# A decoder layer on one core: attention units of half sequences, handled in pairs

## The edit

A unit is now one half of four sequences: with q the group of four, unit 2q holds the positions 0 to 31 of each (early), unit 2q+1 the positions 32 to 63 (late). In self attention an early unit sees 32 keys, so its scores, maximum, shift, exponential, transposes and copies have half the width. The mask covers one triangle of 32 by 32 (early: before the scores; late: behind them, on the second half of the keys). Score matmuls write 32 rows each, eight to a unit in place of four. The values of self attention are laid out by key half, with eight copies of 32 partitions to a part in place of two of 64. Units 2p and 2p+1 form pair p: their weighing is done together in the odd rounds (t = 2p+3), projection, residual, statistics, normalisation and its transposes in the even rounds (t = 2p+4). The residual rows are loaded by DMAs of their own, the output leaves in one DMA per tile, some loads and side products change places, and TensorE opens with five matmuls of zeros in place of three.

```diff
+        def early_keys(u):
+            return u < TILES and u % 2 == 0
+        def halves(u):
+            return 1 if early_keys(u) else 2
+        def weighed(t):
+            p = (t - 3) // 2
+            return p if t % 2 == 1 and 0 <= p < PAIRS else None
+        def projected(t):
+            p = (t - 4) // 2
+            return p if t % 2 == 0 and 0 <= p < PAIRS else None
...
             def scores(t):
-                if t >= 3:
-                    pe.wait_ge(mixed_ready, t - 2)
-                if a == 0 and t > 0:
-                    mask(slot)
-                for b in range(2):
+                if t >= 4 and slot == 0:
+                    pe.wait_ge(mixed_ready, (t - 2) // 2)
+                if a == 0 and t > 0 and slot == 0:
+                    mask(t)
+                for b in range(PB):
...
             def project(t):
-                w = t - 3
-                if 0 <= w < UNITS:
-                    pe.wait_ge(mixed_ready, w + 1)
+                p = projected(t)
+                if p is not None:
+                    pe.wait_ge(mixed_ready, p + 1)
...
             def xn_transpose(t):
-                u = t - 3
-                if u >= 0:
-                    pe.wait_ge(xn_ready, u + 1)
+                p = projected(t)
+                if p is not None:
+                    pe.wait_ge(xn_ready, 2 * (p + 1))
...
-                    nc.tensor.transpose(act_ps[:, 0:P], xn[:, u % 2, :], ident[:]).then_inc(xnT_ready, 1)
+                    for l in range(2):
+                        mm = nc.tensor.transpose(act_ps[:, l * P:(l + 1) * P], xn[:, l, :], ident[:])
+                    mm.then_inc(xnT_ready, 1)
...
             def weigh(t):
-                v = t - 2
-                if 0 <= v < UNITS:
+                p = weighed(t)
+                if p is None:
+                    return
+                pe.wait_ge(probsT_copied, half_count(2 * p + 1))
...
             def residual(t):
+                    nc.vector.tensor_tensor(summed[:], dve_ps[:, 0:2 * D].rearrange("p (l d) -> p l d", l=2),
+                                            res[:, n, 2 * q:2 * q + 2, :], ALU.add).then_inc(summed_ready, 1)
+                    dve.wait_ge(summed_ready, p + 1)
+                    for l in range(2):
+                        nc.vector.bn_stats(stats[:, l, :], summed[:, l, :]).then_inc(stats_ready, 1)
+                    for l in range(2):
+                        dve.wait_ge(stats_ready, 2 * p + l + 1)
+                        nc.vector.bn_aggr(mv[:, l, :], stats[:, l, :]).then_inc(mv_ready, 1)
...
             def mix(t):
+                p = weighed(t)
+                if p is not None:
+                    dve.wait_ge(pv_ready, p + 1)
+                    o = mix_bank(p)
+                    nc.vector.reciprocal(rsum[:], o[:, 2 * P:4 * P]).then_inc(rsum_ready, 1)
+                    dve.wait_ge(rsum_ready, p + 1)
+                    nc.vector.tensor_tensor(mixedT[:].rearrange("p l t -> p (l t)"), o[:, 0:2 * P], rsum[:],
+                                            ALU.mult).then_inc(mixed_ready, 1)
...
+            for p in range(PAIRS):
+                pool.wait_ge(mv_ready, 2 * (p + 1))
+                nc.gpsimd.tensor_scalar(veps[:], mv[:, :, 1], EPS, None, ALU.add).then_inc(veps_ready, 1)
+                nc.gpsimd.tensor_tensor(rstd[:], veps[:], neg_half[:, 0:2], ALU.pow).then_inc(rstd_ready, 1)
+                for l in range(2):
+                    nc.gpsimd.tensor_scalar(xn[:, l, :], summed[:, l, :], mv[:, l, 0:1], rstd[:, l:l + 1],
+                                            ALU.subtract, ALU.mult).then_inc(xn_ready, 1)
```

More of the change, by code:

```diff
@@ L227, in build_decoder_layer, with place, half_count, turned @@
         act_keys = probsT_ps[:, 1, 0:P]
+        def place(u):
+            return u // TILES, u % TILES // 2, u % 2
+        def early_keys(u):
+            return u < TILES and u % 2 == 0
+        def halves(u):
+            return 1 if early_keys(u) else 2
+        def half_count(u):
+            return sum(halves(i) for i in range(u + 1))
+        def weighed(t):
[4 more added lines that the diff above has]
+            return p if t % 2 == 0 and 0 <= p < PAIRS else None
+        def turned(t):
+            return max(0, (t - 3) // 2)
+        def early_values(n, j, kh):
+            part = side[n][2]
+            from_ = slice(j // 2 * SEQ + kh * HK, j // 2 * SEQ + (kh + 1) * HK)
+            dst = vals[j * HK:(j + 1) * HK, part * VPART:(part + 1) * VPART].rearrange("p s (n g) v -> p s n g v", n=2)
+            return (dst[:, :, kh, :, j * HD:(j + 1) * HD],
+                    side_bank(n)[from_, :].rearrange("p (s g j d) -> p s g j d", s=VPART, g=GROUPS, j=2)[:, :, :, j % 2, :])
         def read_count(n):
@@ L291, in _ @@
             sp.dma_start(bc["bo0"][:], sa["bo"].partition_broadcast(P)).then_inc(bo0_in, 16)
+            for i in range(TILES):
+                q, l = i // 2, i % 2
+                sp.dma_start(res[:, 0, i, :], x_half[q, l]).then_inc(rows_in, 16)
+            column("bv1", ca["bv"]).then_inc(bv_in[1], 16)
+            load_w(1, "o")
             def load_expert(i):
                 if i in (2, 3):
-                    sp.wait_ge(res0_ready, 1)
+                    sp.wait_ge(pro_ready, NEXT_T + 1)
                 elif i >= RAW + E:
@@ L375, in side_read @@
                     nc.scalar.copy(srcT[:, a, part * 512 + skip:part * 512 + 512], side_bank(n)[:, skip:]).then_inc(pro_act, 1)
+                elif what == "V" and a == 0:
+                    act.wait_ge(vals_zeroed[part], 1)
+                    for j in range(GH):
+                        for kh in range(2):
+                            ins = nc.scalar.copy(*early_values(n, j, kh))
+                    ins.then_inc(pro_act, 1)
                 elif what == "V":
-                    act.wait_ge(vals_zeroed[part], 1)
-                    if a == 1:
-                        act.wait_ge(pv_ready, (part + 1) * TPC)
+                    act.wait_ge(vals_cleared[part], 3)
                     for par in range(2):
@@ L440, in probsT_copy @@
                 if 0 <= u < UNITS:
+                    a, q, l = place(u)
                     if u >= 2:
[L442 to L446, removed]
+                        act.wait_ge(pv_ready, u // 2)
+                    for half in range(halves(u)):
+                        act.wait_ge(probsT_ready, half_count(u - 1) + half + 1)
+                        if a == 1:
+                            dst = pairT[:, half * 4:half * 4 + 4, l, :]
+                        else:
+                            dst = late_keysT if half else early_keysT[:, :, l, :]
+                        nc.scalar.copy(dst, probsT_ps[:, half, :].rearrange("p (n t) -> p n t", t=P)).then_inc(probsT_copied, 1)
             def side_stage(t):
@@ L627, in scores @@
                     pe.wait_ge(*read_count(side_of(t - 1)))
-                if t >= 3:
-                    pe.wait_ge(mixed_ready, t - 2)
-                if a == 0 and t > 0:
-                    mask(slot)
-                for b in range(2):
+                if t >= 4 and slot == 0:
+                    pe.wait_ge(mixed_ready, (t - 2) // 2)
+                if a == 0 and t > 0 and slot == 0:
+                    mask(t)
+                for b in range(PB):
                     for half in range(2):
                         r = slice(half * SEQ, (half + 1) * SEQ)
[L635 to L638, removed]
+                        cols = scores_ps[b * HK:(b + 1) * HK, slot, half, :]
+                        if a == 1:
+                            cols = cols.rearrange("p (h k) -> p h k", k=SEQ)
+                            keys = keys_bd[r, s % 2, :, q % 2 * PB + b, :]
+                        elif slot == 0:
+                            cols = cols[:, 0:HP * HK].rearrange("p (h k) -> p h k", k=HK)
+                            keys = keys_half[r, s, :, q % 2, 0, b * HK:(b + 1) * HK]
+                        else:
+                            cols = cols.rearrange("p (h l k) -> p h l k", l=2, k=HK)
+                            keys = keys_half[r, s, :, q % 2, :, b * HK:(b + 1) * HK]
+                        mm = nc.tensor.matmul(cols, qT[r, slot, b * HK:(b + 1) * HK], keys,
+                                              start=(a == 1 or slot == 1), stop=(a == 1 or slot == 0), skip_group_check=True)
+                if a == 0 and slot == 1:
+                    mm = mask(t)
                 mm.then_inc(scores_ready, 1)
@@ new lines, in weigh @@
+                if p is None:
+                    return
+                a, q = p // LPAIRS, p % LPAIRS
+                pe.wait_ge(probsT_copied, half_count(2 * p + 1))
+                pe.wait_ge(*read_count(product("V", a, q // 2)))
+                if p == PAIRS - 1:
+                    pe.wait_ge(summed_ready, PAIRS - 1)
+                else:
+                    pe.wait_ge(shifted, t)
+                if p == 0:
+                    pe.wait_ge(ones_set, 8)
+                o = mix_bank(p)
```

(133 more changed lines are left out.)

321 lines of the change are left out of this document (139 added, 182 removed), and 6 rows, old and new, of the table side.

## The program it belongs to

```python
def _attn(q_in, k_in, v_in, wq, bq, wk, bk, wv, bv, wo, bo, causal):
    Q, Kp, V = (q_in @ wq + bq), (k_in @ wk + bk), (v_in @ wv + bv)   # split into 16 heads of 8
    scores = jnp.einsum('bqhd,bkhd->bhqk', Q, Kp) / jnp.sqrt(HD)
    if causal:
        scores = jnp.where(jnp.tril(jnp.ones((Sq, Sk), bool)), scores, -jnp.inf)
    a = jax.nn.softmax(scores, axis=-1)
    return jnp.einsum('bhqk,bkhd->bqhd', a, V).reshape(Bq, Sq, Dm) @ wo + bo
...
x = _layernorm(x + _attn(x, x, x, ..., True), ln1_g, ln1_b)
x = _layernorm(x + _attn(x, ctx, ctx, ..., False), ln2_g, ln2_b)
x = _layernorm(x + _moe(x, router_w, router_b, e_w1, e_b1, e_w2, e_b2), ln3_g, ln3_b)
```

## Baseline

| what | value |
|---|---|
| median time | 186.88 us |
| profiled execution: its own time, its span | 187.54 us, 185.8 us |
| TensorE (PE) busy | 174.4 us, 94% |
| VectorE (DVE) busy | 158.3 us, 85% |
| ScalarE (ACT) busy | 136.4 us, 73% |
| GpSimd (POOL) busy | 95.3 us, 51% |
| mean granted clock of TensorE | 0.996 |
| the chain that ended last | PE 73%, DVE 19%, issue 4% |

### One profiled run, no edit

One profiled execution on the slowest core, in us unless ns is written; L12 is line 12 of the kernel. 1 busy time (PEld: TensorE's weight loads), 2 busy tenths in 40 slices (PEclk: granted clock), 3 DMA queues, 4 the chain that ended last, 5 costly groups with the idle time before them and its releaser, 6 DMA issues.

```text
span 185.8 us, 4770 instructions
## 1 busy us (share of the span) xinstructions
PE 174.4 (94%) x1742; PEld 128.4 (69%) x1742; DVE 158.3 (85%) x306; ACT 136.4 (73%) x243; POOL 95.3 (51%) x140
## 2 busy tenths in 40 slices
PE   6999799999999999998999999999999999999860
PEld 2467466657667656766788888887888888888750
DVE  4487788877998999997999799989988998777784
ACT  3347757878888768869997888879887889888600
POOL 7469999886699468876569999100000200000011
PEclk9999999999999999999999999999999999999998
DMA  4637402116115200221000591000048110000001
GB/s 112 189 55 177 127 4 64 30 30 185 25 44 153 58 4 0 60 63 54 5 0 13 178 288 38 0 0 0 0 120 276 64 45 14 4 0 0 0 0 56
DMA packets 15270, 11.77 MB, mean 63 GB/s; under 512 B 2904, under 2 KB 11904, under 8 KB 15248
## 3 DMA queue, kind: packets, MB, share of 16 engines
q1 hardware_dynamic: 14688, 11.28, 21.3%
q10 hardware_dynamic: 560, 0.20, 0.4%
HBM read 10.39 MB, written 0.56 MB: 59 GB/s over the span
## 4 chain that ended last, share of the span: by engine, by line
PE 73%; DVE 19%; issue 4%; ACT 1%; DMA 1%; DVEq 0%; ACTq 0%
PE probsT_ps L814 16%; PE scores_ps L797 7%; PE scores_ps L799 7%; PE scores_ps L798 7%; PE dve_ps L814 6%; PE scores_ps L635 5%; DVE rsum L965 5%; DVE probs L955 4%; PE probsT_ps L733 4%; PE scores_ps L696 3%; DVE top L942 3%; PE dve_ps L654 2%; PE scores_ps L703 2%; PE act_ps L583 2%; PE scores_ps L565 2%
## 5 line engine op out<-in xcount | busy, mean ns | idle before, releaser
L509 ACT ACTIVATE probs<-scores_ps,bias_cols 128x512 f32<-128x512 f32 x64 | 44.3, 696 | 13.7 <-PE scores_ps L799 11.5
L1051 DVE TENSOR_TENSOR h_lo<-probs,h_hi 128x512 fp32r<-128x512 f32 x64 | 46.2, 760 | 8.0 <-ACT h_hi L501 7.8
L501 ACT CAST h_hi<-probs 128x512 fp32r<-128x512 f32 x64 | 38.1, 625 | 0.0
L1323 POOL TENSOR_TENSOR rstd<-ve,neg_half 128x2 f32<-128x2 f32 (+1 forms) x3 | 2.8, 927 | 63.1 <-DVE ve L1090 63.1
L797 PE MATMUL scores_ps<-y2T_hi,w_hi 128*128 128x512 f32 x64 | 25.8, 404 | 0.0
L798 PE MATMUL scores_ps<-y2T_lo,w_hi 128*128 128x512 f32 x64 | 25.1, 392 | 0.0
L799 PE MATMUL scores_ps<-y2T_hi,w_lo 128*128 128x512 f32 x64 | 25.1, 392 | 0.0
L942 DVE TENSOR_REDUCE top<-scores_ps 128x16 f32<-128x1024 f32 x16 | 19.3, 1208 | 3.8 <-PE scores_ps L635 3.8
L455 ACT ACTIVATE probs<-probs 128x1024 f32<-128x1024 f32 x16 | 16.9, 1059 | 3.7 <-DVE probs L955 2.4
L955 DVE TENSOR_TENSOR probs<-scores_ps,top 128x1024 f32<-128x1024 f32 x16 | 19.4, 1215 | 0.1
L814 PE MATMUL probsT_ps<-h_hi,w_hi 128*128 128x512 f32 (+1 forms) x48 | 18.4, 382 | 0.5 <-DVE h_lo L1051 0.5
(11 more groups left out here) (171 smaller groups left out, 359.2 us busy)
## 6 DMA issues: line engine op xcount, KB each, us to landing
vals<-gates_dram SPq DMA_DIRECT2D x16, 256.0 KB, 5.6
raw_sb<-in_L_xattn_e_w SPq DMA_DIRECT2D x8, 256.0 KB, 3.1
x_sb<-in_L_xattn_e_w SPq DMA_DIRECT2D x8, 256.0 KB, 3.3
ctx_sb<-in_ctx SPq DMA_DIRECT2D x2, 256.0 KB, 6.3
spread<-keysT SPq DMA_DIRECT2D x32, 16.0 KB
x_sb<-in_x SPq DMA_DIRECT2D x1, 256.0 KB, 3.1
out<-x_sb SPq DMA_DIRECT2D x1, 256.0 KB, 2.3
out<-x_sb SPq DMA_DIRECT2D x2, 128.0 KB, 1.9
```

The costliest lines, as they stand in the source:

```text
L501: nc.scalar.copy(h_hi[:, n % (2 * FC), :], h_raw[:, n % 4, :]).then_inc(h_hi_ready, 1)
L509: nc.scalar.activation(h_raw[:, n % 4, :], up_bank(n), ACT.Gelu, bias=bias_cols[:, i:i + 1]).then_inc(gelu_ready, 1)
L1051: nc.vector.tensor_tensor(h_lo[:, slot, :], h_raw[:, n % 4, :], h_hi[:, slot, :].bitcast(F32), ALU.subtract).then_inc(h_lo_ready, 1)
```

## Timing with the edit

The changed kernel takes 220.1 us (median of four, 217.03 to 221.15) against 186.79 us: 1.17 times the time before, 95% interval 1.1555 to 1.1845. The profiled execution took 221.15 us, with a span of 219.4 us against 185.8, so 33.6 us are to be found.

The account below looks back on a forecast made before the run. VectorE sets the attention's pace before; joined pairs were to be bound by a ring of waits. Plus 12 us for six rings, minus 4 in the opening, experts unchanged: plus 8, so 195 us, 187 to 201 in 8 of 10 cases.

Parts of the forecast that it names:

- one ring of waits: In the attention, a joined pair's closed chain of waits through the engines: about 11.2 us, against 9.2 for two rounds.
- plus 12 us in the six pairs of rounds: Between the fourth and last maximum, six rings of waits were to add 12 us.
- minus 4 in the opening: The first three rounds, without mixing and partly halved, were to give back about 4 us.
- the saved work: VectorE's halved maxima and shifts in self attention, and fewer, wider operations: some 6 us saved over the kernel.
- The experts follow unchanged: The experts, behind the attention, were to follow unchanged and add nothing to the time.
- The 0.35 us a pair: Throughout the attention, fewer and wider operations on VectorE were to save about 0.35 us a pair.

## Afterwards

### Why the prediction was wrong

The prediction was 195 us, with a range of 187 to 201; the kernel took 220.1. The direction was right, and so was the length of one ring of waits. The prediction's sum was plus 12 us in the six pairs of rounds between VectorE's fourth and last maximum, minus 4 in the opening and nothing in the experts: plus 8. The traces show plus 17.6, plus 3.7 and plus 12.3. Of the 25.6 us that the sum lacked, the experts are 12.3, the opening 7.7 and the pairs 5.6.

**Main cause.** The change put waits in place of the saved work, at three places, and TensorE paid for some of them twice. First, both units of a pair must be normalised and turned before the odd unit's scores, which closes a ring of waits through all engines: the six pairs took 72.54 us in place of 54.95, and turning the normalised rows one round later in five of them gave back 8 to 10 us of the whole. Second, new loads stand ahead of the context: loading the context first gave back 10 us. Both together gave back 16 to 18 us, down to 202.25, so these two are about half of the loss. Third, the last two units end in one chain at the start of the experts; bringing the last pair forward as well gave back another 2 to 3 us. Filling TensorE's waits with matmuls of zeros, with the waits left in place, gave back 5 to 6 us, so a part of the first two losses is the lower clock behind the waits; these 5 to 6 us are not to be added to the others.

**The ring: right, and too small.** The prediction added residual, GpSimd, transposes and scores, weighing, reciprocal, and shift to 11.2 us a pair. Four of the six pairs took 10.3 to 10.8 (89.07 to 99.77 for the last), and in a late pair each term was within 0.3 us of its size. The sum was the right one: it followed a pair round through four engines rather than adding up busy time. But it was applied to all six pairs alike, as +12 us, and two were worse: the first took 16.5 us and the third 13.6. In the first, the odd unit's scores ran at a granted clock of 0.50 (1.96 us in place of 1.09), and the values' copies, eight pieces on ScalarE for 2.98 us in place of two for 1.17, stood ahead of the queries' copy that the transposes wait for (2.21 us):

```profile
37.38 2.98 ACT L437 COPY vals<-scores_ps 32x256 f32<-32x256 f32 x8 [2.62 <-PE scores_ps L631]
...
40.90 0.66 PE L770 MATMUL act_ps<-ident,xn 128*128 128x128 f32 x2 [2.21 <-ACT qT L461]
41.49 1.96 PE L736 MATMUL scores_ps<-spread,qT 64*32 64x512 f32 x16
```

In the third, the weighing of both units (56.14 to 58.49 us) ran at about half the clock. With zeros in the waits and the clock at 1.00 the two still took 13.8 and 12.0 us, so the clock is about half of what they took beyond a ring, and the rest is not shown by a run.

**The opening: the wrong sign.** The prediction let the first three rounds give back 4 us, since they are partly halved and have no mixing. It had no term for the change's new loads. Eight loads of residual rows took 4.98 us to issue on the one queue, two more followed, and the context was issued 6.9 us later while its transposes were wanted a round earlier. The fourth maximum came 3.7 us late rather than 4 early; with the context first it came at 16.99 us, 6.5 us ahead of the kernel before, so the saving was there and the queue order ate it.

**The clock: left out.** No term stood for it, since the page before shows TensorE at full clock throughout. There TensorE had work in every slice, and the change took that away. After the wait for the context the clock was 0.50 for some 10 us, and again after shorter waits. The Trainium skill, page "TensorE: Matmul & The Clock Gate", Part 1 on the HAM clock gate, says that the gate knows two rates, 1.2 and 2.4 GHz, and follows how busy the engine has lately been. The trace agrees: 0.50 or 1.00, and a value between only in stretches in which it switched.

**"The experts follow unchanged": false by 12.3 us.** This is the largest part of what the sum lacked. From the last maximum to the experts' ninth up step 24.12 us passed in place of 16.82. The last two units, whose normalisations had started 5.07 us apart, now came as one chain of reciprocal (1.74 us), projection, residual and normalisation (2.67 us for both). VectorE's new order, which puts more subtractions for the experts ahead of the last reciprocal and residual, is part of it. At the first of them VectorE sat 3.77 us idle for ScalarE, and the last reciprocal started 1.98 us behind the end of its weighing (0.60 before). This is read from the traces and not shown by a run of its own. With the last pair's weighing, reciprocal, product and projection earlier, the routing in that gap and the last transposes later, all at once, the stretch took 18.3 us.

Behind the ninth up step 5.0 us were lost. Of these, 2.4 went to the output: the last row operations end at 183.52 us before and 214.75 after, and the span ends 2.3 us behind that before and 4.7 after, with eight stores in place of three. The stores were not run by themselves, so their share is read from the traces alone. The other 2.6 arise where the up steps run at half the clock, but the clock is not what they hang on. With the context loaded first these steps ran at full clock, and the stretch still took 94.9 us in place of 95.5 (90.5 before), with VectorE waiting 2.5 us for the gates instead. What holds it there is open.

**The saved work was real and did not reach the time.** VectorE did 7.1 us less, of which the halved maxima and shifts are 4.0 (19.3 to 17.3 and 19.4 to 17.4 us). The 0.35 us a pair that the prediction gave to wider operations was an estimate without a row; a reciprocal of 256 columns took 1.76 us against two of 0.95, and a residual 0.41 against two of 0.28. The Trainium skill, page "Perfetto Trace Analysis", section "Optimizing Scalar/DVE Operations", says that grouping into larger operations can help an engine that is saturated, and that where an engine isn't, but makes bubbles on others, breaking up instructions may let work end sooner. The first half fits: grouping saved 0.14 us a reciprocal on VectorE, which was closed in the late rounds before. For the second the trace shows only the bubbles, 2.77 us a late pair on VectorE; no run here broke the operations up again.

**What stays open.** The best of these kernels is still 13 us above the time before. Of these, 7.4 us lie behind the ninth up step (97.9 us in place of 90.5). The values' copies in eight pieces, the offset that the first projection waits for (2.68 us), VectorE's order at the start of the experts and the stores were not put back one by one.

### What to carry to other kernels

Before units of a pipeline are joined, write down the ring that one joined unit runs through all engines, in the order in which each engine issues, and compare its length with the work that is left to fill it: here 10.77 us a pair joined against 8.34 unjoined. Check every transfer that a change puts ahead of others on a queue against the first user behind it. And price a long new wait of TensorE twice: once as the wait, once as the matmuls behind it at half the clock. Last, check the stage that is said to follow unchanged: its start may be built around the order in which the work used to arrive.

### What the hardware showed that was not expected

Matmuls of zeros in the waits made the kernel 5 to 6 us faster with no wait removed: 33 of them took 7.39 us, and eight transposes behind them 1.04 us in place of 1.91.

GpSimd's normalisation of two units took 1.58 us in the attention and 2.67 us at the start of the experts, where VectorE subtracts two SBUF tensors beside it (`h_lo`). The Trainium skill, page "GPSIMD Engine Reference", section "Specifications", says that GpSimd shares its SBUF interfaces with VectorE and contends with VectorE instructions with two SBUF inputs; the times agree, though no run here took VectorE's instruction away.

Sixteen score matmuls that write 32 rows each, in place of eight that write 64, cost no more: 1.09 us for a unit in both kernels.
